# Experts of a DiT block: two slots per instruction, silu in place in PSUM, routing weights spread by DMA

## The chip, the cores and the metric

One core of a Trainium2 chip. The metric is the device time of one execution in microseconds, median over the runs. The core has five engines with instruction queues of their own, which meet through semaphores: TensorE (PE), VectorE (DVE), ScalarE (ACT), GpSimd (POOL) and SyncE (SP, which here issues DMAs).

## What is computed

The program is two adaLN blocks over 8 batches of 512 tokens of width 128: differential attention and a feed-forward net, then a selective scan and a mixture of experts. The change is in the last of these four, and what it has to compute, per batch, is

```python
# x: [512, 128]; h = layernorm(x) * (1 + cb) + sb;  E = 64 experts of F = 64, TOP_K = 8
shared = silu(h @ Ws_up) @ Ws_down
aff = h @ centroids.T
_, idx = top_k(aff + expert_biases, 8)
w = sigmoid(take(aff, idx));  w = w / (sum(w) + 1e-8)
cw = zeros(T, 64).at[arange, idx].add(w)          # routing weights
hid = silu(einsum('td,edf->etf', h, W_up))
routed = einsum('etd,te->td', einsum('etf,efd->etd', hid, W_down), cw)
out = x + gb * (shared + routed)
```

## The kernel before

All 64 experts are computed for every token, and the routing weight, zero for most, is multiplied in between up and down. Two experts of 64 hidden units fill 128 partitions: that is a slot. A batch has 32 slots of experts and one for the shared net, `SLOTS = 33`, each over the batch's 512 tokens. Products are made of float16 pieces: an operand is its rounded value and what the rounding left, and three matmuls (`product`, L1719 to L1721) take high x high, low x high, high x low.

A slot T goes through the engines in this way:

1. PE, up: three matmuls into bank `ub[T % 2]` (L1719 to L1721, rows `ub<-e_hTh`). Then one more, L1750, spreads the two experts' routing weights over the partitions, into `e_cb[T % 2]`, from a selector matrix `sel` and the turned weights `parts`.
2. ACT: silu from the bank into SBUF, `act_u` (L1821).
3. DVE: times the weights in `e_cb`, into `e_hid` (L1913; the shared slot is only scaled, L1915).
4. ACT: rounds it to float16, `hid_h` (L1807, `round_hidden`).
5. POOL: subtracts for the remainder, `hid_l` (L1667, `split_hidden`).
6. PE, down: three matmuls that add to `e_yb` over the batch's 33 slots (rows `e_yb<-hid_h`, `hid_l`).

Each engine's order is written out by hand. PE does up of slot T, then down of slot T - `DOWN_LAG`, 3. ACT does silu of T, then the rounding of T - 1. `hid`, `hid_h` and `hid_l` have `RING = 5` places; `free` gives the semaphore value at which the last user of a place or bank is done.

Between the slots of batch r the next batch b = r + 1 is prepared, at fixed slots: normalising (DVE, L896), turning (PE, `pre_turn`), shift and scale (ACT, `pre_h`, two activations, L1789), affinities (PE, `route`, L1708), bias and top eight (DVE, L1857 to L1884), a sigmoid (ACT, L1796, which loads ACT's table anew, and silu after it once more), division and a doubling copy `cw` (DVE, L1891), turning of the weights (PE, L1714), and their split into two float16 parts (ACT `high`, DVE `split`). Batch r - 1 is finished there too: ACT scales `e_yb` by the gate (`gate_result`), PE turns it back (`turn_back`), DVE adds it to x (`residual`), SP stores it (L1642). `rounds` gives the sequence: a preparation alone, batch 0, a loop over batches 1 to 6, batch 7, a finish.

The mean and variance of all batches' tokens are taken by `token_stats` (L885 to L890) at the start of the stage: of batch 0 first, of the other seven after the first `pre_norm`. `W_SCALE` is a factor 64 on the expert weights.

Of the kernel before, what the change touches and what calls it, by code (L numbers as in the profile page):

```python
# [1557 lines left out]
def experts(nc, d, k, out):  # L1558
# [3 lines left out]
    SLOTS = ET + 1  # L1562
    RING = 5
    DOWN_LAG = 3
    LOW = 2.0 ** 11
    with ExitStack() as ctx:
# [3 lines left out]
        def ps(name):  # L1570
            return ctx.enter_context(nc.psum_tensor(name, [P, 512], F32))

        def sem(name):
# [4 lines left out]
        pick = sb("e_pick", [P, ET, 2], FP16)  # L1578
        sel = sb("sel_e", [P, ET, P], FP16)
# [19 lines left out]
        consts, sel_ready = sem("e_consts"), sem("e_sel_ready")  # L1599
        cent_psum, cent_ready = sem("cent_psum"), sem("cent_ready")  # L1600
        xn_ready, xT_done, hT_ready, aff_done, sig_ready, cw_ready, cwT_done, high_ready, low_read, parts_ready = (
            sem("e_" + n) for n in ("xn_ready", "xT_done", "hT_ready", "aff_done", "sig_ready", "cw_ready", "cwT_done",
                                    "high_ready", "low_read", "parts_ready"))
        biased_ready, top_ready, gate_ready = sem("biased_ready"), sem("top_ready"), sem("gate_ready")
        u_done, c_done, silu_ready, hid_ready, hid_rounded, split_ready, down_done, yg_ready, turned, x_ready, hT_split = (
            sem("e_" + n) for n in ("u_done", "c_done", "silu_ready", "hid_ready", "hid_rounded", "split_ready", "down_done", "yg_ready",
                                    "turned", "x_ready", "hT_split"))
        stored, passed = sem("stored"), sem("e_passed")
        dve_setup, dve_pre = sem("e_dve_setup"), sem("e_dve_pre")
        block = ctx.enter_context(nc.Block())  # L1610

        CREDITS = {silu_ready: RING, hid_ready: RING, split_ready: RING, down_done: RING, yg_ready: 1, turned: 1, x_ready: 1, parts_ready: 2, low_read: 1,
# [3 lines left out]
        def place(T):  # L1616

            return T % (RING - 1) if T < ET else RING - 1

        def bank(T):  # L1620
            return T % 2

        def free(q, T, where):

            before = min(n for n in range(1, SLOTS + 1) if where((T - n) % SLOTS) == where(T))
            return q - before + 1 + RING
# [318 lines left out]
```

## Time and profile before

| | us |
|---|---|
| runs | 1944.62, 1944.66, 1953.48 |
| median | 1944.66 |
| the profiled execution | 1951.15 |
| its span, first to last instruction | 1949.4 |
| of it the expert stage, from its first up matmul | 444.2 |

The profile is of one execution; its time lies 6.5 us over the median, and 1.75 over its own span. "Busy" of a matmul is modelled and overlaps the next one, so starts are the better measure of PE's pace. The mean granted TensorE clock is 0.858 over the span, and 1.00, that is 2.4 GHz, in the expert stage.

### The profile page before, as it was taken

The page shows a single profiled execution, that of the slowest core. Times are in us where ns is not written, and L with a number is a line of the kernel's source. Part 1 is how long each engine was busy: PE and PEld are TensorE (multiplying, and loading weights), DVE is VectorE, ACT ScalarE, POOL GpSimd, SP SyncE. Part 2 cuts the span into 40 slices and gives each one's busy share as a digit, 9 for nine tenths or more (in the row PEclk, how much of TensorE's full clock was granted, in tenths as well). Part 3 has the DMA queues.
Part 4 walks back from the last instruction along what each step waited for, and adds up shares of the span by engine and source line. Part 5 has one row for each costly group of instructions (what it writes and reads, how often), then busy time and mean ns, then how long its engine had stood idle before and what let it go on. Part 6 is the DMA issues. An engine that isn't in the chain of part 4 may idle for free. (4 is left out here: it accounts for less than half of the span.)

```text
span 1949.4 us, 31869 instructions
## 1 busy us (share of the span) xinstructions
PE 1489.7 (76%) x9038; PEld 645.1 (33%) x9101; DVE 1355.2 (70%) x2374; ACT 1105.3 (57%) x1927; POOL 920.6 (47%) x986
## 2 busy tenths in 40 slices
PE   3488888888888888735654767777665999999998
PEld 2133333333333333312441222222222444444443
DVE  3666767686767677556766989989997555555554
ACT  1176666666666667615635444444333777777776
POOL 2033424242424344218853445555431777767776
PEclk7589888888888889867876888788777999999999
DMA  3232212121212221000003000000000000000000
GB/s 93 90 99 58 83 49 81 50 84 52 83 54 77 62 68 43 10 1 0 1 13 75 1 0 0 0 0 0 0 1 0 1 7 5 5 5 5 3 3 11
DMA packets 58378, 62.18 MB, mean 32 GB/s; under 512 B 10284, under 2 KB 43720, under 8 KB 58312
## 3 DMA queue, kind: packets, MB, share of 16 engines
q1 hardware_dynamic: 56872, 59.29, 10.5%
q10 hardware_dynamic: 1440, 2.10, 0.4%
q8 instruction: 30, 0.49, 0.1%
q14 instruction: 36, 0.29, 0.1%
HBM read 33.58 MB, written 27.26 MB: 31 GB/s over the span
## 5 line engine op out<-in xcount | busy, mean ns | idle before, releaser
L854 DVE TENSOR_REDUCE bmax<-p1b 128x4 f32<-128x512 f32 x640 | 414.0, 686 | 179.9 <-PE p1b L617 173.2
L559 ACT ACTIVATE pT<-p2b 128x512 f32<-128x512 f32 x640 | 349.4, 604 | 120.3 <-PE p2b L669 119.2
L1667 POOL TENSOR_TENSOR hid_l<-e_hid,hid_h 128x512 f16<-128x512 f32 x264 | 305.8, 1162 | 137.4 <-ACT hid_h L1807 136.4
L1913 DVE TENSOR_TENSOR e_hid<-act_u,e_cb 128x512 f32<-128x512 f32 x256 | 174.8, 686 | 186.7 <-ACT act_u L1821 154.1
L511 POOL CAST nsp<-qneg 128x16 bf16<-128x16 f32 x64 | 12.6, 197 | 479.3 <-DVE qneg L865 479.3
L1821 ACT ACTIVATE act_u<-ub 128x512 f32<-128x512 f32 x264 | 157.4, 596 | 83.1 <-PE ub L1721 80.1
L683 PE MATMUL ob<-pT,vs 128*32 128x512 f32 (+3 forms) x2048 | 200.7, 478 | 1.3 <-POOL pT L520 1.3
L1528 DVE TENSOR_TENSOR_SCAN hs<-dA,dBx 128x512 f32<-128x512 f32 x128 | 183.4, 1433 | 17.0 <-ACT dA L1434 11.0
L1250 POOL TENSOR_TENSOR ch<-hs,csb 128x512 f32<-128x512 f32 x64 | 81.0, 1266 | 208.7 <-DVE hs L1528 157.2
L1807 ACT ACTIVATE hid_h<-e_hid 128x512 f16<-128x512 f32 x264 | 164.9, 625 | 20.8 <-DVE e_hid L1913 17.8
L669 PE MATMUL p2b<-qs,ks 50*128 50x512 bf16 (+3 forms) x1024 | 136.5, 326 | 52.1 <-ACT pT L559 50.4
L617 PE MATMUL p1b<-ks,qs 48*128 48x128 bf16 (+2 forms) x1792 | 138.4, 263 | 37.1 <-DVE bmax L854 37.0
L1327 PE MATMUL bb<-bcp,sel 96*128 (+1 forms) x128 | 59.6, 467 | 124.7 <-DVE dBx L1519 124.4
L1304 PE MATMUL yb<-ch,ident 128*128 128x512 f32 x256 | 153.1, 702 | 0.5 <-POOL ch L1250 0.5
L520 POOL TENSOR_SCALAR_AFFINE_SELECT pT<-pT 128x1280 f32<-128x1280 f32 (+2 forms) x192 | 145.0, 787 | 11.6 <-ACT pT L559 11.6
L621 PE MATMUL p1b<-causal,identb 128*128 128x512 bf16 x193 | 90.9, 471 | 34.9 <-DVE bmax L854 22.2
L669 PEld LDWEIGHTS p2b<-qs,ks 50*128 50x128 bf16 x1024 | 35.0, 95 | 226.2 <-ACT pT L559 138.8
L1719 PE MATMUL ub<-e_hTh,w_high 128*128 (+1 forms) x264 | 100.7, 382 | 9.6 <-ACT act_u L1821 7.5
L1719 PE MATMUL e_yb<-hid_h,w_high 128*128 128x512 f16 x264 | 100.2, 380 | 8.4 <-POOL hid_l L1667 5.2
L1434 ACT ACTIVATE dA<-dt,nA 128x512 f32 (+1 forms) x128 | 87.7, 713 | 28.0 <-DVE hs L1528 25.1
L1720 PE MATMUL ub<-e_hTl,w_high 128*128 (+1 forms) x264 | 100.6, 381 | 0.0
L1721 PE MATMUL ub<-e_hTh,w_low 128*128 (+1 forms) x264 | 100.6, 381 | 0.0
(252 smaller groups left out, 2836.1 us busy)
## 6 DMA issues: line engine op xcount, KB each, us to landing
q_stacks<-parts SPq DMA_DIRECT2D x96, 128.0 KB
k_stacks<-parts SPq DMA_DIRECT2D x96, 128.0 KB
qs<-q_stacks SPq DMA_DIRECT2D x128, 96.0 KB, 2.2
ks<-k_stacks SPq DMA_DIRECT2D x128, 96.0 KB, 2.2
qs<-nparts SPq DMA_DIRECT2D x128, 4.0 KB
out_dram<-x_tok SPq DMA_DIRECT2D x8, 256.0 KB, 2.3
wmod<-L_wmod SPq DMA_DIRECT2D x2, 384.0 KB, 6.8
w<-L_ffn_W SPq DMA_DIRECT2D x2, 256.0 KB, 5.5
```

The lines of the kernel that those rows point to most:

```text
L520: pool.affine_select(out=block_ap, in_=block_ap, compare_op=ALU.is_ge, fill=0.0, base=0, pattern=[[0, n], [1, P]], channel_multiplier=-1). ...
L559: act.activation(pT[:, g2 % 2, stored(w), :], p2b[bank_of(g2, w)][:, :], ACT.Exp, scale=SCALE).then_inc(exp_done, 1)
L669: mm = pe.matmul(p2b[bank_of(g, 2 * t + j)][:, at:at + S - c * P], ks[rows, slot, head, c * P:(c + 1) * P], qs[rows, slot, head, c * P:S], ...
L683: mm = pe.matmul(ob[32 * m:32 * m + 32, c * P:S], vs[:, a, c, m // 2, :], pT[:, a, u, at:at + n], start=(c == 0), stop=(c == TILES - 1), s ...
L854: dve.tensor_reduce(to, bank, AX, ALU.max).then_inc(first_read, 1)
L1304: pe.matmul(yb[:, :], k.ident[:, :], ch[:, n % CH_RING, :], start=False, stop=(n == N - 1), skip_group_check=True).then_inc(y_acc, 1)
L1528: dve.tensor_tensor_scan(hs[:, n % CH_RING, :], dA[:, n % 4, :], dBx[:, n % 2, :], 0.0, ALU.mult, ALU.add).then_inc(scan_done, 1)
L1667: pool.tensor_tensor(hid_l[:, place(T), :], hid[:, place(T), :], hid_h[:, place(T), :], ALU.subtract).then_inc(split_ready, 1)
L1719: pe.matmul(to, w[0], high, start=start, stop=False, skip_group_check=True)
L1807: act.activation(hid_h[:, place(T), :], hid[:, place(T), :], ACT.Copy).then_inc(hid_rounded, 1)
L1821: act.activation(act_u[:, bank(T), :], ub[bank(T)][:, :], ACT.Silu, scale=1.0 / W_SCALE).then_inc(silu_ready, 1)
L1913: dve.tensor_tensor(hid[:, place(T), :], act_u[:, bank(T), :], cb[bank(T)][:, :], ALU.mult).then_inc(hid_ready, 1)
```

## The change

- *Pairs.* Two slots are one step: 16 pairs and the shared slot, `STEPS = 17`. `ub` is two sets of two neighbouring PSUM banks, and ACT, DVE and POOL work on 1024 columns with one instruction, PE with 12 matmuls per pair. `DOWN_LAG` is 2 steps, `RING` 3.
- *Silu in place.* ACT writes silu over the banks that it reads; DVE reads it there. `act_u` is gone.
- *Weights by transfers.* The turned weights are scaled by ACT into `turned_shares` (64 x 512 f32), SP saves them to a tensor in DRAM, and for each pair loads each expert's row into 64 partitions of `share`, which has four places. The selector, its matmul (L1750), `cb`, the doubling copy and the split into two parts are gone, and with them POOL's and ACT's set-up of the selector.
- *Statistics batch by batch.* `batch_stats(b)` replaces `token_stats` for all: of batch 0 at the start, of batch 1 after the first preparation, then of b + 1 after pair 11. The loop is over batches 1 to 5, and batch 6 is written out, since it has no statistics to take.

The diff, cut to its core (most removed lines can be seen in the kernel above):

```diff
-    SLOTS = ET + 1
-    RING = 5
-    DOWN_LAG = 3
+    PAIRS = ET // 2
+    STEPS = PAIRS + 1
+    SETS = 2
+    RING = 3
+    SHARES = 4
+    DOWN_LAG = 2
+    shares_dram = nc.dram_tensor("shares", [B, E, S], F32).ap()
...
+        turned_shares = sb("turned_shares", [E, S])
+        share = sb("share", [P, SHARES, 2, S])
+        hid = sb("e_hid", [P, RING, 2, S])
+        hid_h, hid_l = sb("hid_h", [P, RING, 2, S], FP16), sb("hid_l", [P, RING, 2, S], FP16)
-        ub = [ps(f"ub{i}") for i in range(2)]
-        cb = [ps(f"e_cb{i}") for i in range(2)]
+        ub = [ps(f"ub{i}", 2) for i in range(SETS)]
...
+        def place(p):
+            return p % RING
+        def pair_set(p):
+            return p % SETS
+        def slots(p):
+            return range(2 * p, min(2 * p + 2, ET + 1))
+        def free(q, p, where):
+            before = min(n for n in range(1, STEPS + 1) if where((p - n) % STEPS) == where(p))
...
+                def save():
+                    b = r + 1
+                    sp.wait_ge(shares_ready, b + 2)
+                    sp.dma_start(shares_dram[b, :, :], turned_shares[:, :]).then_inc(shares_saved, 16)
...
+                if main:
+                    sp.wait_ge(shares_saved, (r + 1) * 16)
+                    for p in range(PAIRS):
+                        before = p - SHARES if p >= SHARES else p - SHARES - 1
+                        if p >= SHARES or post:
+                            sp.wait_ge(hid_ready, r * STEPS + before + 1 + RING)
+                        rows = shares_dram[r, 4 * p:4 * p + 4, :].rearrange("(t a) s -> a t s", a=2)
+                        for a in range(2):
+                            sp.dma_start(share[a * EF:(a + 1) * EF, p % SHARES, :, :],
+                                         rows[a, :, :].partition_broadcast(EF)).then_inc(share_loaded[p % SHARES], 16)
+                        if post and p == DOWN_LAG + SHARES + 2:
+                            store()
+                        if pre and p == PAIRS - 2:
+                            save()
...
+                def split_hidden(r, p):
+                    n = len(slots(p))
+                    pool.wait_ge(hid_rounded, r * STEPS + p + 1)
+                    pool.tensor_tensor(flat(hid_l[:, place(p), 0:n, :]), flat(hid[:, place(p), 0:n, :]), flat(hid_h[:, place(p), 0:n, :]),
+                                       ALU.subtract).then_inc(split_ready, 1)
...
+                def up(p):
+                    pe.wait_ge(hid_ready, free(r * STEPS + p, p, pair_set))
+                    for n, T in enumerate(slots(p)):
+                        mm = product(ub[pair_set(p)][:, n, :], weights(0, T), hTh[:, r % 2, :], hTl[:, r % 2, :], True, True)
+                    mm.then_inc(u_done, 1)
+                def down(r, p):
+                    pe.wait_ge(split_ready, r * STEPS + p + 1 + RING)
+                    if p == 0:
                         pe.wait_ge(yg_ready, r + 1)
+                    for n, T in enumerate(slots(p)):
+                        mm = product(yb[:, :], weights(1, T), hid_h[:, place(p), n, :], hid_l[:, place(p), n, :], T == 0, T == ET)
+                    mm.then_inc(down_done, 1)
...
-                        product(ub[bank(T)][:, :], weights(0, T), hTh[:, r % 2, :], hTl[:, r % 2, :], True, True).then_inc(u_done, 1)
-                            pe.matmul(cb[bank(T)][:, :], sel[:, T, :], parts[:, r % 2, :], start=True, stop=True).then_inc(c_done, 1)
+                    for p in range(STEPS):
+                        up(p)
                         if pre:
-                            for at, f in ((3, pre_turn), (7, route), (20, turn_weights)):
+                            for at, f in ((1, pre_turn), (3, route), (11, turn_weights)):
+                                if p == at:
                                     f()
+                        if p >= DOWN_LAG:
+                            down(r, p - DOWN_LAG)
+                            down(r - 1, p - DOWN_LAG + STEPS)
+                        if post and p == DOWN_LAG + 1:
...
-                def high():
+                def scaled_shares():
                     act.wait_ge(cwT_done, b + 2)
+                    if main:
+                        act.wait_ge(shares_saved, b * 16)
+                    act.activation(turned_shares[:, :], preb[0:E, :], ACT.Copy, scale=W_SCALE).then_inc(shares_ready, 1)
...
+                def round_hidden(r, p):
+                    n = len(slots(p))
+                    q = r * STEPS + p
                     act.wait_ge(hid_ready, q + 1 + RING)
+                    act.wait_ge(down_done, free(q, p, place))
+                    act.activation(flat(hid_h[:, place(p), 0:n, :]), flat(hid[:, place(p), 0:n, :]), ACT.Copy).then_inc(hid_rounded, 1)
...
+                        u = flat(ub[pair_set(p)][:, 0:len(slots(p)), :])
+                        act.wait_ge(u_done, r * STEPS + p + 1)
+                        act.activation(u, u, ACT.Silu, scale=1.0 / W_SCALE).then_inc(silu_ready, 1)
+                        if p:
+                            round_hidden(r, p - 1)
+                            round_hidden(r - 1, STEPS - 1)
                         if pre:
-                            for at, f in ((4, pre_h), (10, sigmoid), (21, high)):
+                            for at, f in ((1, pre_h), (4, sigmoid), (12, scaled_shares)):
+                                if p == at:
...
+            def batch_stats(b):
+                for c in range(TILES):
+                    last = dve.bn_stats(bn[:, c, :], k.x[:, b * TILES + c, :])
+                link(last)
+                for c in range(TILES):
+                    last = dve.bn_aggr(stat[:, c, :], bn[:, c, :])
+                link(last)
+                link(dve.tensor_scalar(var[:, :], stat[:, :, 1], EPS, None, ALU.add))
+                rsqrt_steps(dve, link, var[:, :], half[:, :], rstd[:, :], rtmp[:, :])
...
-                def double():
-                    dve.tensor_copy(cw[:, :, :, :], rest[:, :, :].unsqueeze(2).broadcast_to([P, TILES, 2, E])).then_inc(cw_ready, 1)
-                steps = ((0, pre_norm), (9, bias), (10, largest), (11, strike), (12, mask), (13, chosen), (14, total), (15, share), (16, double))
-                    dve.tensor_tensor(low[E:2 * E, :], preb[E:2 * E, :], lo, ALU.subtract).then_inc(low_read, 1)
...
+                def divide():
+                    dve.tensor_tensor(rest[:, :, :], rest[:, :, :], wsum[:, :].unsqueeze(2).broadcast_to([P, TILES, E]), ALU.mult).then_inc(cw_ready, 1)
+                def next_stats():
+                    batch_stats(b + 1)
+                steps = ((0, pre_norm), (3, bias), (4, largest), (5, strike), (6, mask), (7, chosen), (8, total), (9, divide))
...
+                    for p in range(STEPS):
+                        q = r * STEPS + p
+                        n = len(slots(p))
+                        u, h = flat(ub[pair_set(p)][:, 0:n, :]), flat(hid[:, place(p), 0:n, :])
+                        dve.wait_ge(silu_ready, q + 1)
+                        dve.wait_ge(split_ready, free(q, p, place))
+                        if p < PAIRS:
+                            dve.wait_ge(share_loaded[p % SHARES], (r * USES + p // SHARES + 1) * 32)
+                            dve.tensor_tensor(h, u, flat(share[:, p % SHARES, :, :]), ALU.mult).then_inc(hid_ready, 1)
                         else:
+                            dve.tensor_scalar(h, u, W_SCALE, None, ALU.mult).then_inc(hid_ready, 1)
...
+                        if ahead and p == 11:
+                            next_stats()
                 elif pre:
+                    for _, f in steps:
                         f()
-                            token_stats(dve, setup_link, k, range(1, B))
+                    next_stats()
```

In program order, PE's queue in the middle of a batch. Before, in batch 0, with the waits that stand ahead of an instruction (`ub` is up, `e_cb` the weights, `e_yb` down):

```order
L1750 MATMUL e_cb<-cw_parts,sel_e 128x512 [waits e_hid_ready]
L1719 MATMUL e_yb<-hid_h,w_high 128x512 [waits e_split_ready]
L1720 MATMUL e_yb<-hid_l,w_high 128x512
L1721 MATMUL e_yb<-hid_h,w_low 128x512
L1746 REGISTER_ALU
L1719 MATMUL ub<-e_hTh,w_high 128x512 [waits e_silu_ready]
L1720 MATMUL ub<-e_hTl,w_high 128x512
L1721 MATMUL ub<-e_hTh,w_low 128x512
L1750 MATMUL e_cb<-cw_parts,sel_e 128x512 [waits e_hid_ready]
L1719 MATMUL e_yb<-hid_h,w_high 128x512 [waits e_split_ready]
L1720 MATMUL e_yb<-hid_l,w_high 128x512
L1721 MATMUL e_yb<-hid_h,w_low 128x512
```

The same of the changed kernel, one whole step of its loop:

```order
L1747 MATMUL ub<-e_hTh,w_high 128x512 [waits e_hid_ready]
L1748 MATMUL ub<-e_hTl,w_high 128x512
L1749 MATMUL ub<-e_hTh,w_low 128x512
L1747 MATMUL ub<-e_hTh,w_high 128x512
L1748 MATMUL ub<-e_hTl,w_high 128x512
L1749 MATMUL ub<-e_hTh,w_low 128x512
L1747 MATMUL e_yb<-hid_h,w_high 128x512 [waits e_split_ready]
L1748 MATMUL e_yb<-hid_l,w_high 128x512
L1749 MATMUL e_yb<-hid_h,w_low 128x512
L1747 MATMUL e_yb<-hid_h,w_high 128x512
L1748 MATMUL e_yb<-hid_l,w_high 128x512
L1749 MATMUL e_yb<-hid_h,w_low 128x512
```

The matmul `e_cb` has gone, and six down matmuls wait at one time for one value of `e_split_ready`, POOL's. The wait of up is now for DVE's product (`e_hid_ready`), since the bank is read until then, instead of for silu.

ACT's queue, before, two slots' worth and a bit:

```order
L1821 ACTIVATE act_u<-ub 128x512 [waits e_hid_ready,e_u_done]
L1807 ACTIVATE hid_h<-e_hid 128x512 [waits e_down_done,e_hid_ready]
L1821 ACTIVATE act_u<-ub 128x512 [waits e_hid_ready,e_u_done]
L1807 ACTIVATE hid_h<-e_hid 128x512 [waits e_down_done,e_hid_ready]
L1821 ACTIVATE act_u<-ub 128x512 [waits e_hid_ready,e_u_done]
```

and changed, two pairs' worth and a bit:

```order
L1846 ACTIVATE ub<-ub 128x1024 [waits e_u_done]
L1833 ACTIVATE hid_h<-e_hid 128x1024 [waits e_down_done,e_hid_ready]
L1846 ACTIVATE ub<-ub 128x1024 [waits e_u_done]
L1833 ACTIVATE hid_h<-e_hid 128x1024 [waits e_down_done,e_hid_ready]
L1846 ACTIVATE ub<-ub 128x1024 [waits e_u_done]
```

The sequence is the same, silu of one step before the rounding of the step before it, with twice the columns.

SP's queue at the start of the stage, changed (before it held only the stores of results):

```order
L1650 DMA shares<-turned_shares 64x512 [waits e_shares_ready]
L1664 DMA share<-shares 64x2x512 [waits shares_saved]
L1664 DMA share<-shares 64x2x512 x7
L1664 DMA share<-shares 64x2x512 [waits e_hid_ready]
L1664 DMA share<-shares 64x2x512
L1664 DMA share<-shares 64x2x512 [waits e_hid_ready]
```

The save of batch 0's weights stands ahead of the first loads, and from the fifth pair on each load of a place waits for the product four pairs earlier.

## Rows read from the trace of the kernel before

**Rows 1.** The page of the profiled execution, its first line

```profile
span 1949.4 us, 31869 instructions
```

**Rows 2.** Window of the expert stage: busy PE, PEld, DVE, ACT, POOL; clock, DMA, GB/s

```profile
1505.20:1949.40 444.20, 422.12 (x1984) 194.20 (x1984) 239.96 (x454) 333.01 (x579) 313.61 (x271) 1.00 0.02 5
```

**Rows 3.** Groups by form, 1505 to 1949.4: busy us, mean ns, idle before, what ended it

```profile
L1667 POOL TENSOR_TENSOR hid_l<-e_hid,hid_h 128x512 f16<-128x512 f32 x264 | 305.8, 1162 | 137.4 <-ACT hid_h L1807 136.4
L1913 DVE TENSOR_TENSOR e_hid<-act_u,e_cb 128x512 f32<-128x512 f32 x256 | 174.8, 686 | 186.7 <-ACT act_u L1821 154.1 <-POOL hid_l L1667 25.0 <-PE e_cb L1750 5.0
L1807 ACT ACTIVATE hid_h<-e_hid 128x512 f16<-128x512 f32 x264 | 164.9, 625 | 20.8 <-DVE e_hid L1913 17.8 <-PE e_yb L1721 2.3
L1821 ACT ACTIVATE act_u<-ub 128x512 f32<-128x512 f32 x264 | 157.4, 596 | 83.1 <-PE ub L1721 80.1 <-DVE e_hid L1913 2.0
...
L1821 ACT ACT_TABLE_LOAD x8 | 10.3, 1283 | 0.1
...
L1789 ACT ACTIVATE e_hT<-e_preb,mod 128x512 f32<-128x512 f32 x7 | 5.4, 772 | 0.0
```

**Rows 4.** Timeline of the middle of a batch: start us, duration us, engine, line

```profile
1700.82 1.16 POOL L1667 TENSOR_TENSOR hid_l<-e_hid,hid_h 128x512 f16<-128x512 f32 x1 [0.56 <-ACT hid_h L1807]
...
1702.04 0.39 PE L1719 MATMUL e_yb<-hid_h,w_high 128*128 128x512 f16 x1
...
1703.12 0.38 PE L1721 MATMUL ub<-e_hTh,w_low 128*128 x1
...
1703.54 0.60 ACT L1821 ACTIVATE act_u<-ub 128x512 f32<-128x512 f32 x1
...
1704.03 0.62 ACT L1807 ACTIVATE hid_h<-e_hid 128x512 f16<-128x512 f32 x1
...
1705.50 0.38 PE L1719 MATMUL e_yb<-hid_h,w_high 128*128 128x512 f16 x1
...
1707.01 0.38 PE L1719 MATMUL e_yb<-hid_h,w_high 128*128 128x512 f16 x1
...
1707.49 0.62 ACT L1807 ACTIVATE hid_h<-e_hid 128x512 f16<-128x512 f32 x1
...
1708.19 1.16 POOL L1667 TENSOR_TENSOR hid_l<-e_hid,hid_h 128x512 f16<-128x512 f32 x1 [0.79 <-ACT hid_h L1807]
```

**Rows 5.** Wide instructions of other stages, by source line: min/median/max ns

```profile
L267 ACT ACTIVATE gate_a<-psum_g x1: 1024/1024/1024, 22.3 to 22.3; 128x1024 f32<-128x1024 f32 x1
...
L1242 POOL TENSOR_TENSOR w_low<-w_experts,w_high x8: 2182/3108/3114, 1060.7 to 1438.3; - x5, 128x1056 f16<-128x1056 f32 x3
...
L529 POOL TENSOR_TENSOR og<-og,o x8: 2337/2362/2368, 214.5 to 839.6; 128x1024 f32<-128x1024 f32 x8
```

**Rows 6.** Timeline at the start of the expert stage

```profile
1486.26 3.62 ACT L1777 ACTIVATE sel_e<-e_pick 128x4096 f16<-128x4096 f16 x1
...
1487.09 1.09 PE L1699 MATMUL e_preb<-ident,e_xn 128*128 128x128 f32 x4 [4.84 <-DVE e_xn L896]
...
1491.27 1.97 PE L1708 MATMUL routeb<-centT,e_hT 128*128 128x64 f32 x8 [3.09 <-ACT e_hTh L1789]
...
1497.31 0.42 DVE L1857 TENSOR_TENSOR biased<-routeb,ebias 128x256 f32<-128x256 f32 x1
...
1502.18 1.11 PE L1714 MATMUL e_preb<-ident,cw 128*128 128x128 f32 x4 [8.94 <-DVE cw L1891]
...
1507.59 0.69 DVE L1913 TENSOR_TENSOR e_hid<-act_u,e_cb 128x512 f32<-128x512 f32 x1 [2.48 <-ACT act_u L1821]
```

**Rows 7.** DMA issues of the page: count, KB each, us from issue to landing

```profile
out_dram<-x_tok SPq DMA_DIRECT2D x8, 256.0 KB, 2.3
```

**Rows 8.** 2 us windows in the attention stage, columns as in rows 2

```profile
108.00:110.00 2.00, 1.30 (x12) 0.51 (x12) 1.52 (x3) 2.00 (x5) 2.00 (x4) 1.00 0.88 255
...
220.00:222.00 2.00, 0.77 (x16) 0.43 (x17) 1.88 (x4) 0.00 (x0) 0.00 (x0) 0.98 0.47 136
222.00:224.00 2.00, 1.86 (x11) 0.94 (x11) 1.88 (x3) 0.00 (x0) 0.00 (x0) 0.50 0.52 171
```

More of the change, by code:

```diff
@@ L1577, in experts @@
         centT = sb("centT", [P, E])
-        pick = sb("e_pick", [P, ET, 2], FP16)
-        sel = sb("sel_e", [P, ET, P], FP16)
+        bn = sb("e_bn", [P, TILES, 6])
+        stat = sb("e_stat", [P, TILES, 2])
+        var, half, rstd, rtmp = (sb(n, [P, TILES]) for n in ("e_var", "e_half", "e_rstd", "e_rtmp"))
         xn = sb("e_xn", [P, TILES, D])
@@ L1613, in experts @@
                    biased_ready: 1, top_ready: 1, aff_done: 1, cwT_done: 1}
         LOADS = 2 * 16
[L1616 to L1625, printed above, removed]
+        def place(p):
[4 more added lines that the diff above has]
+            return range(2 * p, min(2 * p + 2, ET + 1))
@@ L1638, in _, with step, store @@
         @block.sync
         def _(sp):
-            with sp.Fori(0, B) as r:
-                sp.wait_ge(x_ready, r + 2)
-                sp.dma_start(out[r, :, :].rearrange("(i p) d -> p i d", p=P), k.x[:, bass.ds(r * TILES, TILES), :]).then_inc(stored, 16)
+            def step(r, pre, main, post, ahead):
+                def save():
+                    b = r + 1
+                    sp.wait_ge(shares_ready, b + 2)
+                    sp.dma_start(shares_dram[b, :, :], turned_shares[:, :]).then_inc(shares_saved, 16)
+                def store():
+                    sp.wait_ge(x_ready, r + 1)
+                    sp.dma_start(out[r - 1, :, :].rearrange("(i p) d -> p i d", p=P), k.x[:, bass.ds((r - 1) * TILES, TILES), :]).then_inc(stored, 16)
+                if main:
[12 more added lines that the diff above has]
+                            save()
+                elif pre:
+                    save()
+                else:
+                    store()
@@ L1643, in _ @@
+            rounds(sp, step)
             sp.wait_ge(stored, B * 16)
@@ L1648, in _, with step @@
                 pool.sem_inc(s, n)
-            pool.memset(pick[:, :, :], 0.0).then_inc(consts, 1)
-            pool.wait_ge(consts, 1)
-            for a in range(2):
-                for base, fill in ((0, W_SCALE), (E, W_SCALE / LOW)):
-                    view = pick[:, :, a]
-                    pool.affine_select(out=view, in_=view, compare_op=ALU.not_equal, fill=fill, base=-base - a,
-                                       pattern=[[-2, ET]], channel_multiplier=1).then_inc(consts, 1)
-                    pool.wait_ge(consts, 2 + 2 * a + (1 if base else 0))
-            def step(r, pre, main, post):
+            def step(r, pre, main, post, ahead):
                 def split_h():
@@ L1679, in step @@
                 else:
-                    split_hidden(r - 1, SLOTS - 1)
+                    split_hidden(r - 1, STEPS - 1)
             rounds(pool, step)
@@ L1690, in _, with step @@
             pe.wait_ge(cent_ready, 1)
-            def step(r, pre, main, post):
+            def step(r, pre, main, post, ahead):
                 b = r + 1
@@ L1711, in turn_weights @@
                 def turn_weights():
+                    pe.wait_ge(loaded, LOADS)
                     pe.wait_ge(cw_ready, b + 1)
                     for c in range(TILES):
-                        mm = pe.transpose(preb[:, c * P:(c + 1) * P], cw[:, c, :, :].rearrange("p a e -> p (a e)"), k.ident[:, :])
+                        mm = pe.transpose(preb[0:E, c * P:(c + 1) * P], rest[:, c, :], k.ident[:, :])
                     mm.then_inc(cwT_done, 1)
@@ L1763, in step @@
                 else:
-                    for T in range(SLOTS - DOWN_LAG, SLOTS):
-                        down(r - 1, T)
+                    for p in range(STEPS - DOWN_LAG, STEPS):
+                        down(r - 1, p)
                     turn_back()
```

145 lines of the change are left out of this document (44 added, 101 removed).

## The prediction

> **What bounds the kernel now.** I read four views, from coarse to fine. The window over the expert stage [rows 2] comes first: of its 444.2 us TensorE is busy in 422.1 at granted clock 1.00 (2.4 GHz), and no other engine is above 333.0. That is 22.8% of the span [rows 1], and the only stage that the change touches. The groups [rows 3] then show idle time of DVE, ACT and POOL that is nearly all spent waiting for the engine ahead (154.1, 80.1 and 136.4 us), so the chain PE, ACT, DVE, ACT, POOL, PE has air in it. The timeline of three slots [rows 4] gives the pace: the first down matmul of one slot starts at 1705.50, of the next at 1707.01. These 1.51 us hold seven matmuls (three up, one that spreads the weights, three down), 0.2155 us each; an instruction's own 0.38 us is 0.165 us longer than that pitch. TensorE sets the pace; the rest is to be read as latency.
>
> That latency has a loop in it, which is slack now. ACT does silu of slot T+1 before it rounds slot T; POOL takes slot T from ACT; PE multiplies it down, and only then does up of slot T+4, whose end lets ACT go on. Handoffs from [rows 4]: matmul end 1703.50 to silu 1703.54 (0.04); silu 1703.54 to the next ACT instruction 1704.03 (0.49 of its 0.60, they overlap by 0.11); rounding's end 1708.11 to POOL 1708.19 (0.08); POOL's end 1701.98 to the down matmul 1702.04 (0.06). The loop is 0.49 + 0.63 + 0.08 + 1.16 + 0.06 + six matmuls 1.29 + 0.165 + 0.04 = 3.92 us for three slots (lag 3), 1.31 a slot against TensorE's 1.51. It doesn't bind.
>
> What is left of 444.2: 264 slots at 1.51 are 398.6; 2.4 pass before the first product (1505.2 to 1507.6, [rows 6]); the end (rounding, POOL, three down matmuls, gate, turning back, residual, and 2.3 for the store [rows 7]) is about 7. The other 36.2 are what the seven prepared batches put between slots, 5.2 each.
>
> **The change, part by part.** *TensorE's work*: the weight-spreading matmul goes, 256 of them at 0.2155 = 55 us. A pair costs 12 pitches, 2.59 us, where two slots cost 3.02. Were TensorE still the bound, that would be the gain.
>
> *The same loop, with pairs.* All in it is now twice as wide, and the lag is two pairs. PE's order is up(p), down(p-2), up(p+1), down(p-1); ACT's is silu(p+1), then rounding(p). So: up(p+1) ends, silu(p+1), rounding(p), POOL(p), down(p), up(p+3). That is one loop for two pairs. Its terms:
> - silu, 1024 wide, from PSUM: 1.02 by the one row of that width [rows 5], less the overlap 0.11: 0.91. Its result goes to PSUM, for which there is no row; below I allow 0.86, 1024 columns at the 0.84 ns that a column costs from 512 to 1024 with no fixed part, above 1.19, two narrow ones; I take the row of equal width.
> - rounding: 0.625 [rows 3] plus what 512 further columns cost in [rows 5], 1.024 - 0.596 = 0.43: 1.06.
> - POOL's subtraction: the same operation and types, 1056 wide, took 2.182 at least [rows 5]; 512 wide 1.162. That is 1.87 ns a column, 2.12 for 1024. Upper bound here: the f32 sum of that width, 2.36.
> - down and up: 12 matmuls, 2.59, and 0.165.
> - handoffs: 0.04 + 0.08 + 0.06 = 0.18.
> The sum is 0.91 + 1.06 + 2.12 + 2.59 + 0.165 + 0.18 = 7.02 us for two pairs: **3.51 a pair, where two slots took 3.02**. TensorE then waits 0.92 us per pair at the split of the pair to be multiplied down. DVE's product is not in the loop: twice 0.686 at most, 1.37, begins at 1.1 after its up ends and is done at about 2.5, and the rounding that wants it can't start before 3.51 + 0.9.
>
> POOL's price is where rule and rows have to be weighed. The eight rows of [rows 5] range from 2.18 to 3.11 us, and in the scan stage DVE was busy beside them. With 3.0 instead of 2.12 the pair costs 3.95 and the change 60 us more. The Trainium skill (GPSIMD Engine Reference, 1. Specifications) says that GpSimd shares its SBUF interfaces with VectorE, and that they contend when the DVE instruction has two SBUF inputs or a 2-port mode. By it the product would stay clear of POOL, since one input is PSUM. The present product is also of one PSUM and one SBUF input and POOL's mean beside it is 1162, so 2.12 is what I take.
>
> *A batch*: 16 wide steps and one narrow. Half the sum of 17 loops, less one narrow piece of each kind (silu 0.42, rounding 0.43, POOL 0.96, down and up 0.645 each, 3.10): (17 x 7.02 - 3.10)/2 = 58.1.
>
> *What is put between steps.* ACT has two activations of 0.77 for the next batch, a sigmoid of 0.4 between two table loads of 1.283 [rows 3], a copy of 0.6, a gate of 0.67; PE turns back in 0.6: 6.4 us. A piece in one of two interleaved loops costs half its length in the mean, 3.2; the present 5.2 is the upper bound. I take 4.1; the last batch has 0.6. The next batch's statistics are new in the loop, some 4 us of short DVE instructions after pair 11. DVE idles 3.51 - 1.37 = 2.1 a pair, and the rounding of pair 12 wants its product 2.0 later than DVE would have it: hidden. Uncovered, they would cost about 2 us a batch.
>
> *The start.* ACT's 3.62 of spreading the selector go: it ended at 1489.88, the transpose ahead of it at 1488.18, so 1.7 are won. The statistics of 28 tiles go from DVE's way: affinities ended at 1493.24, their bias was added at 1497.31 [rows 6]; now at 1491.7. From there to the turning of the weights were 4.87, less the doubling copy 0.47: 1496.1. Turn 1.11, scaled copy 0.64: 1497.8. New is a trip through DRAM: a save of 128 KB, a load of two times 256 KB. A 256 KB store lands in 2.3 [rows 7]; save 2.4, loads between 2.3 and 4.6, I take 3.4: first product at 1503.6 instead of 1507.6.
>
> *Later loads* have four places: a load is issued when the product four pairs earlier is done and wanted 4 x 3.51 - 1.4 = 12.6 us later. 512 KB in 3.51 are 149 GB/s, where two microseconds in the attention stage show 255 GB/s [rows 8]. Hidden.
>
> **The sum.** Seven batches at 58.1 + 4.1, one at 58.7: 494.1. The end is 7 and one more for a wide last pair, 8. 1503.6 + 494.1 + 8 = 2005.7, a span 56.3 longer than 1949.4 [rows 1]. The profiled execution took 1951.15, 1.75 more than its span and 6.5 more than the median; 2005.7 + 1.75 - 6.5 = **2001**, against 1944.66.
>
> **The rivals.**
> - *TensorE still sets the pace* (the other side). A batch is 16.5 x 2.59 = 42.7, plus 5.2: seven of 47.9, one of 42.7, and 8 give 386; 1503.6 + 386 + 1.75 - 6.5 = 1885. It needs a loop of 5.17. Break-even: 445.8 - 8 - 7 x 4.1 - 0.6 = 408.5 in eight batches, 51.1 each, a loop of 6.19, 0.83 shorter than mine. Only POOL could give so much, by a wide subtraction of 1.29; the 2.182 at 1056 wide speaks against it. Chance 0.08.
> - *The two cancel*, within 0.5%: 0.04.
> - *TensorE's clock falls.* It now pauses 1.85 us in each 7.02. In the attention stage the clock was 0.98 while PE was busy 0.77 of 2.00 us, and 0.50 (1.2 GHz) in the 2 us after [rows 8]; but with 1.30 of 2.00 busy it was 1.00. Mine has 1.47 of 2. At the low level a pair is 5.17: if it holds for a fifth of the stage, 0.2 x 1.66 x 135 = 45 us more, 2046. The Trainium skill (TensorE: Matmul & The Clock Gate, A second HAM failure mode: psum-queue depth-cycling) says that short idle times between groups of matmuls, as they cycle through PSUM banks, make the clock swing. The present stage shows none of it, at 95% busy. Chance 0.14.
> - *Shares come late.* For a landing at 15 us instead of 12.6, a pair costs 0.6 more, 77 us: 2078. Against it stand 2.3 us for 256 KB. Chance 0.06.
> - My forecast: 0.68.
>
> **How the numbers follow.** A measurement here tells about 0.5% from no change. Bounds of the forecast's own terms over 135 pairs: silu at 0.86 takes 11 off, extras of 3.2 another 6: 1984. POOL at 2.36 adds 16, extras of 5.2 another 8, silu at 1.19 another 12: 2037 together. The range takes in the clock's case up to a fifth: 1980 to 2046. Slower 0.68 + 0.14 + 0.06 = 0.88, same 0.04, faster 0.08.
>
> **What would show it.** In the profile after: groups of wide silu near 1.02, rounding 1.06, POOL 2.12 us; 128 pairs at 3.5 us from down to down; PE idle before the first e_yb matmul of a pair, released by POOL's hid_l, about 100 us in all; DVE's product released by silu and hardly by a share's DMA; the clock at 1.00; first product near 1503.6. The prediction is wrong if PE's idle time is released by something else, or if wide POOL instructions cost far less than twice the narrow ones.

## The result and the profile after

| | median us | runs | ratio to before, 95% interval |
|---|---|---|---|
| before | 1945.71 | 4 | |
| changed | 2015.67 | 4 (2009.38 to 2023.99) | 1.0353 [1.0307, 1.0400] |

The change makes the kernel 70.0 us slower. The profiled execution of it took 2009.38 us; its page and the window of the expert stage from the first product on, to be read beside [rows 1] and [rows 2] (busy PE, PEld, DVE, ACT, POOL; clock, DMA share, GB/s):

```profile
span 2007.6 us, 30486 instructions
```

```profile
1493.60:2007.60 514.00, 385.06 (x1716) 165.13 (x1716) 270.73 (x431) 297.56 (x320) 288.31 (x143) 0.97 0.53 135
```

TensorE was busy 95% of the stage before, and is busy 75% of a longer one now. The stages ahead of the experts are the same code in both, and still their last instruction (DVE's residual of the scan, L1496) starts at 1480.7 before and at 1469.0 here; in the eleven kernels profiled below it lies between 1470.6 and 1485.0. So spans are not to be subtracted. From that residual to the end it is 468.7 us before and 538.6 now, 69.9 more, which is the difference of the medians.

The groups of the stage by form, from 1498 us on, beside [rows 3] (busy us, mean ns, idle before, what ended it):

```profile
L1693 POOL TENSOR_TENSOR hid_l<-e_hid,hid_h 128x1024 f16<-128x1024 f32 x128 | 271.3, 2124 | 217.4 <-ACT hid_h L1833 217.4
L1949 DVE TENSOR_TENSOR e_hid<-ub,share 128x1024 f32<-128x1024 f32 x126 | 153.7, 1224 | 226.8 <-ACT ub L1846 218.7 <-issue 4.9 <-DVE rest L1920 1.5
L1833 ACT ACTIVATE hid_h<-e_hid 128x1024 f16<-128x1024 f32 x127 | 133.2, 1049 | 11.2 <-DVE e_hid L1949 11.2
L1846 ACT ACTIVATE ub<-ub 128x1024 f32<-128x1024 f32 x126 | 127.2, 1009 | 193.0 <-PE ub L1749 192.3
L1747 PE MATMUL e_yb<-hid_h,w_high 128*128 128x512 f16 x264 | 104.0, 394 | 108.4 <-POOL hid_l L1693 108.3
...
L1920 DVE TENSOR_TENSOR rest<-rest,sig 128x256 f32<-128x256 f32 x7 | 15.8, 2252 | 0.0
```

The row of L1747 has most of the lost time: PE sits idle for 108.4 us before the first down matmul of a pair, all but 0.1 of it until POOL's subtraction has ended. The wide instructions cost what rows of their width had shown: POOL 2124 ns, silu in place 1009, rounding 1049. The last row is one that I hadn't seen coming.

The list of waits of the stage (engine, line, what for: us, times, longest) says the same from the waiting side; DVE and ACT wait for the engine ahead of them in the loop:

```profile
POOL hid_l L1693 <- ACT hid_h L1833: 234.1, 120, 16.8
DVE e_hid L1949 <- ACT ub L1846: 218.7, 95, 5.0
ACT ub L1846 <- PE ub L1749: 193.2, 107, 4.7
...
PE e_yb L1747 <- POOL hid_l L1693: 108.3, 87, 2.3
```

One turn of the loop in the timeline, beside [rows 4]:

```profile
1502.25 0.38 PE L1749 MATMUL ub<-e_hTh,w_low 128*128 128x512 f16 x1
...
1502.66 1.01 ACT L1846 ACTIVATE ub<-ub 128x1024 f32<-128x1024 f32 x1 [1.04 <-PE ub L1749]
1503.58 1.05 ACT L1833 ACTIVATE hid_h<-e_hid 128x1024 f16<-128x1024 f32 x1
...
1504.71 2.13 POOL L1693 TENSOR_TENSOR hid_l<-e_hid,hid_h 128x1024 f16<-128x1024 f32 x1 [0.89 <-ACT hid_h L1833]
...
1506.89 0.39 PE L1747 MATMUL e_yb<-hid_h,w_high 128*128 128x512 f16 x1 [0.25 <-POOL hid_l L1693]
...
1509.28 0.38 PE L1749 MATMUL ub<-e_hTh,w_low 128*128 128x512 f16 x1
```

Up of one pair ends at 1502.63, silu follows after 0.03, the rounding of the pair before it at 1503.58, POOL at 1504.71, down at 1506.89, as soon as POOL is done, and up of two pairs later ends at 1509.66: 7.03 us for two pairs.

### The profile page after: what moved, and what is told of

It is laid out like the page before. It is cut to its first block and busy times, and to the rows that moved or that the text cites. A ratio compares the mean times of both kernels' runs of the same rounds, so it can differ in the third digit from the quotient of the medians.

```text
span 2007.6 us, 30486 instructions
## 1 busy us (share of the span) xinstructions
PE 1453.0 (72%) x8845; PEld 612.3 (30%) x8845; DVE 1377.9 (69%) x2300; ACT 1067.2 (53%) x1670; POOL 894.3 (45%) x853
## 5 line engine op out<-in xcount | busy, mean ns | idle before, releaser
L1693 POOL TENSOR_TENSOR hid_l<-e_hid,hid_h 128x1024 f16<-128x1024 f32 (+1 forms) x136 | 280.5, 2068 | 234.1 <-ACT hid_h L1833 234.1
L1949 DVE TENSOR_TENSOR e_hid<-ub,share 128x1024 f32<-128x1024 f32 x128 | 156.1, 1224 | 232.2 <-ACT ub L1846 218.7
L1846 ACT ACTIVATE ub<-ub 128x1024 f32<-128x1024 f32 (+1 forms) x136 | 133.8, 984 | 195.8 <-PE ub L1749 195.1
L683 PE MATMUL ob<-pT,vs 128*32 128x512 f32 (+3 forms) x2048 | 196.1, 471 | 1.3 <-POOL pT L520 1.3
L1747 PE MATMUL e_yb<-hid_h,w_high 128*128 128x512 f16 x264 | 104.0, 394 | 108.4 <-POOL hid_l L1693 108.3
L1833 ACT ACTIVATE hid_h<-e_hid 128x1024 f16<-128x1024 f32 (+1 forms) x136 | 139.1, 1024 | 14.6 <-DVE e_hid L1949 14.6
L621 PE MATMUL p1b<-causal,identb 128*128 128x512 bf16 x256 | 103.8, 436 | 21.7 <-issue 10.6
L1747 PE MATMUL ub<-e_hTh,w_high 128*128 (+1 forms) x264 | 103.2, 391 | 7.2 <-DVE e_hid L1949 7.2
L1748 PE MATMUL e_yb<-hid_l,w_high 128*128 128x512 f16 x264 | 103.4, 392 | 0.0
L1749 PE MATMUL e_yb<-hid_h,w_low 128*128 128x512 f16 x264 | 103.2, 391 | 0.0
```

The source lines that it names most:

```text
L683: mm = pe.matmul(ob[32 * m:32 * m + 32, c * P:S], vs[:, a, c, m // 2, :], pT[:, a, u, at:at + n], start=(c == 0), stop=(c == TILES - 1), s ...
L1693: pool.tensor_tensor(flat(hid_l[:, place(p), 0:n, :]), flat(hid[:, place(p), 0:n, :]), flat(hid_h[:, place(p), 0:n, :]), ALU.subtract).the ...
L1747: pe.matmul(to, w[0], high, start=start, stop=False, skip_group_check=True)
L1748: pe.matmul(to, w[0], low, start=False, stop=False, skip_group_check=True)
L1833: act.activation(flat(hid_h[:, place(p), 0:n, :]), flat(hid[:, place(p), 0:n, :]), ACT.Copy).then_inc(hid_rounded, 1)
L1949: dve.tensor_tensor(h, u, flat(share[:, p % SHARES, :, :]), ALU.mult).then_inc(hid_ready, 1)
```

## The experiments

Times of a group share one chip and its runs of the kernel before. "Stage" is from the scan's last residual to the end in the profiled run: 468.7 before, 538.6 changed. "Falls" counts how often in that run the granted clock went from 1.00 to 0.50 for a few microseconds between the first pairs and the end of the stage; what that costs is read under e3.

| run | median us | ratio to before | stage us | falls |
|---|---|---|---|---|
| *before, beside the first four* | 1950.29 | | | |
| e1_lag3 | 1908.21 | 0.9788 [0.9753, 0.9823] | 432.8 | 1 |
| e2_act_order | 1993.39 | 1.0209 [1.0186, 1.0233] | 514.0 | 2 |
| e5_pool_half | 1962.65 | 1.0066 [1.0048, 1.0084] | 478.4 | 3 |
| e6_lag3_stats | 1893.16 | 0.9699 [0.9680, 0.9719] | 412.4 | 0 |
| *before, beside the next four* | 1950.18 | | | |
| a_again | 2023.36 | 1.0376 [1.0353, 1.0400] | 542.1 | 8 |
| e3_stats_start | 1999.04 | 1.0247 [1.0229, 1.0266] | 521.2 | 2 |
| e4_shares_once | 2018.94 | 1.0364 [1.0341, 1.0386] | 538.1 | 6 |
| e7_slots | 1899.05 | 0.9745 [0.9725, 0.9766] | 417.0 | 0 |
| *before, beside the last three* | 1945.54 | | | |
| e6_again | 1895.75 | 0.9737 [0.9710, 0.9765] | 412.4 | 0 |
| e8_lag4_stats | 1896.27 | 0.9738 [0.9711, 0.9764] | 409.9 | 0 |
| e9_pool_halves | 1990.96 | 1.0231 [1.0201, 1.0261] | 512.0 | 6 |

The first profile of the changed kernel (538.6) has 6 falls, the kernel before none.

**e1_lag3.** The loop passes once in three pairs.

```diff
-    RING = 3
+    RING = 5
-    DOWN_LAG = 2
+    DOWN_LAG = 3
-            return p % RING
+            return p % (RING - 1) if p < PAIRS else RING - 1
```

> The changed kernel with down three pairs behind up instead of two (and five places for hid, hid_h, hid_l instead of three, so that no place is short). Theory, the loop: silu 1.01, rounding 1.05, POOL 2.12, twelve matmuls and handoffs, 7.0 us, now pass once in three pairs, 2.34 a pair; TensorE's 2.59 is longer and sets the pace again. About 0.9 us less for each of 135 pairs: 1890 to 1925 us, PE's idle time before e_yb released by POOL falls from 108 us to under 20. Rival, the wide instructions, the silu in place or the transfers slow the stage by themselves: the time stays within 1% of the changed kernel's 2010 to 2016.

1908.21: 2.1% faster than before, where the change was 3.5% slower, by its lag and the places that go with it. The places alone aren't it: in the changed kernel ACT's rounding, which needs a free place, waits only for DVE's product (the row of L1833), never for PE. The row of the down matmul in it:

```profile
L1747 PE MATMUL e_yb<-hid_h,w_high 128*128 128x512 f16 x264 | 100.4, 380 | 4.7 <-POOL hid_l L1693 3.9 <-ACT e_yg L1838 0.8
```

The wait for POOL has shrunk from 108.3 to 3.9 us. The rival, that wide instructions, silu in place or transfers make the change slower by themselves, falls: all three are still in this kernel.

**e5_pool_half.** One term of the loop made smaller, with PE's work kept: `hid_l` of the second slot isn't made, and `hid_h` is multiplied in its place.

> The changed kernel, but POOL subtracts only the first slot of each pair (512 columns), and the down products of the second slot take the rounded value in place of the remainder: part of the computation is left out. TensorE's work is the same. Theory: POOL's instruction in the loop falls from 2.12 to 1.16 us, the loop by 0.96, the pair by 0.48, times 128: 48 to 61 us less, about 1950 to 1965 us. Rival, ScalarE or the bank wait limits the pace: less than 15 us change.

POOL's instruction is 0.97 us shorter, and from pair 6 to pair 10 of a batch POOL's starts are 2.59 + 3.47 = 6.06 us apart for two pairs instead of 2.60 + 4.43 = 7.03: the term counts in full, one half per pair, as the loop of two pairs says. The stage is 60.2 us shorter, some 5 of it because the clock falls three times instead of six.

**e2_act_order.** ACT rounds pair p-1 first, then does silu of p.

```diff
-                        u = flat(ub[pair_set(p)][:, 0:len(slots(p)), :])
-                        act.wait_ge(u_done, r * STEPS + p + 1)
-                        act.activation(u, u, ACT.Silu, ...)
                         if p:
                             round_hidden(r, p - 1)
                         elif post:
                             round_hidden(r - 1, STEPS - 1)
+                        u = flat(ub[pair_set(p)][:, 0:len(slots(p)), :])
+                        act.wait_ge(u_done, r * STEPS + p + 1)
+                        act.activation(u, u, ACT.Silu, ...)
```

> The changed kernel with ScalarE's two instructions of a step exchanged: it rounds pair p-1 before it does silu of pair p, lag two as in the change. Theory: silu of the next pair leaves the loop, and with it the wait for the next pair's up; the loop is now up, silu 1.01, DVE 1.22, rounding 1.05, POOL 2.12, down, up of the third pair after it, with handoffs 8.6 us for three pairs, 2.87 a pair instead of 3.5. About 0.6 us less for each of 135 pairs: 1915 to 1945 us. Rival, the order on ScalarE is of no account since it idles a third of the stage: within 1% of 2010 to 2016; or slower, since silu now stands behind a rounding that waits for DVE.

A miss: the stage is 24.6 us shorter, not some 80. The loop that I had in mind is gone, but the exchange makes another, which I had not looked for. Its timeline:

```profile
1708.72 1.23 DVE L1949 TENSOR_TENSOR e_hid<-ub,share 128x1024 f32<-128x1024 f32 x1 [2.52 <-ACT ub L1850]
...
1709.97 1.06 ACT L1833 ACTIVATE hid_h<-e_hid 128x1024 f16<-128x1024 f32 x1 [1.29 <-DVE e_hid L1949]
...
1710.94 1.01 ACT L1850 ACTIVATE ub<-ub 128x1024 f32<-128x1024 f32 x1
...
1711.98 1.22 DVE L1949 TENSOR_TENSOR e_hid<-ub,share 128x1024 f32<-128x1024 f32 x1 [1.26 <-ACT ub L1850]
```

Rounding waits for DVE's product, silu of the next pair stands behind the rounding, and the next product waits for that silu: 1711.98 - 1708.72 = 3.26 us a pair, hardly less than the old loop's 3.5. That is the pace of most pairs of this kernel.

**a_again, e3_stats_start, e4_shares_once.** The changed kernel again; the statistics of batches 1 to 7 taken in one piece after the first preparation; and only the first four loads of shares made.

```diff
-                        if ahead and p == 11:
-                            next_stats()
...
-                    next_stats()
+                    token_stats(dve, setup_link, k, range(1, B))
```

> The changed kernel once more, as the measure for the three beside it: 2009 to 2024 us as before.

> The changed kernel, lag two, with the statistics of batches 1 to 7 in one piece after the first preparation instead of batch by batch after pair 11. Theory: in the trace of the changed kernel the statistics take DVE 6 us, the product of pair 12 waits for them and the rounding of it for the product (11.2 us in 6 times): 8 to 14 us less, after 1 to 3 us more at the start. Rival (my prediction's step: the statistics are hidden): 0 to 3 us more.

> The changed kernel, but only the first four pairs of batch 0 load their routing weights; all later products take what lies in the four places: 248 of 256 loads and the right weights are left out. Theory: transfers are hidden and disturb nobody: within 0.5% of the changed kernel beside it. Rival: 135 GB/s into SBUF slow the engines' accesses or the loads hold products up: more than 1% faster.

The transfers cost nothing that can be told: 2018.94 beside 2023.36, and a stage of 538.1 beside the 538.6 of the changed kernel's profile with as many falls of the clock, with 0.04 of the DMA engines' time instead of 0.51.

e3 gains more than even the corrected expectation, 24.3 us of the median and 20.9 of the stage. A batch, from one narrow product to the next in the trace, takes 61.2 us in it, and 64.9 in the changed kernel. But these 3.7 us are two things, which POOL's starts pair by pair tell apart. From pair 11 to pair 15 they follow in 6.01 + 2.44 + 4.58 + 2.08 us in the changed kernel and in 4.00 + 3.03 + 4.00 + 2.08 in e3: 2.0 us, the statistics. And after pair 5 the next start comes 6.61 us later in the changed kernel and 4.94 in e3: 1.7 us, a fall of the clock.

The statistics first. Where their time goes in the changed kernel, at pair 11 and 12 of a batch:

```profile
1729.12 2.12 POOL L1693 TENSOR_TENSOR hid_l<-e_hid,hid_h 128x1024 f16<-128x1024 f32 x1 [2.30 <-ACT hid_h L1833]
...
1730.70 0.57 DVE L1876 TENSOR_SCALAR e_var<-e_stat 128x4 f32<-128x4 f32 x1
...
1732.15 2.13 POOL L1693 TENSOR_TENSOR hid_l<-e_hid,hid_h 128x1024 f16<-128x1024 f32 x1 [0.91 <-ACT hid_h L1833]
...
1732.31 1.98 DVE L68 SCALAR_TENSOR_TENSOR e_rstd<-e_rtmp,e_rstd 128x4 f32<-128x4 f32 x1
...
1735.77 2.36 DVE L1949 TENSOR_TENSOR e_hid<-ub,share 128x1024 f32<-128x1024 f32 x2 [0.29 <-DVE e_rstd L68]
1737.02 1.06 ACT L1833 ACTIVATE hid_h<-e_hid 128x1024 f16<-128x1024 f32 x1 [1.92 <-DVE e_hid L1949]
1738.16 2.12 POOL L1693 TENSOR_TENSOR hid_l<-e_hid,hid_h 128x1024 f16<-128x1024 f32 x1 [3.88 <-ACT hid_h L1833]
```

DVE's instruction on 4 elements at 1732.31 (two SBUF inputs, 0.16 us where POOL is idle) takes 1.98 and ends at 1734.29, POOL's at 1734.28; the one at 1730.70 (one SBUF input; 0.17 in the first statistics of the stage) ends at 1731.27, POOL's at 1731.24. Each waits for the running POOL instruction to end. So the statistics take 6.2 us (1729.26 to 1735.47) instead of 4, and the product that stands behind them starts at 1735.77, with the next pair's right after it; ACT's rounding, which waits for it, starts at 1737.02, and POOL at 1738.16, after 3.88 us idle. In all, from 1498 us on, roundings wait 11.2 us for DVE's product in six places; e3 has one such wait, of 4.3.

The clock then. The same batch around pair 5, first in windows (columns as in [rows 2]), then PE's first down matmuls after the pause:

```profile
1706.00:1708.00 2.00, 0.34 (x2) 0.00 (x0) 1.78 (x10) 1.92 (x3) 1.62 (x1) 1.00 0.35 99
1708.00:1710.00 2.00, 1.44 (x4) 0.58 (x5) 2.00 (x2) 0.35 (x1) 2.00 (x2) 0.64 0.77 227
1710.00:1712.00 2.00, 2.00 (x7) 0.66 (x5) 0.86 (x1) 0.00 (x0) 0.58 (x1) 0.51 0.76 202
1712.00:1714.00 2.00, 2.00 (x11) 0.94 (x10) 0.00 (x0) 0.97 (x2) 0.00 (x0) 1.00 0.32 95
```

```profile
1703.58 0.39 PE L1747 MATMUL e_yb<-hid_h,w_high 128*128 128x512 f16 x1 [1.67 <-POOL hid_l L1693]
...
1708.56 0.61 PE L1747 MATMUL e_yb<-hid_h,w_high 128*128 128x512 f16 x1 [2.21 <-POOL hid_l L1693]
1708.96 0.63 PE L1748 MATMUL e_yb<-hid_l,w_high 128*128 128x512 f16 x1
...
1713.03 1.01 ACT L1846 ACTIVATE ub<-ub 128x1024 f32<-128x1024 f32 x1 [4.67 <-PE ub L1749]
```

PE has paused 1.67 us and, after twelve matmuls, 2.21 more, around ACT's sigmoid and its two table loads. Then the granted clock is 0.50 (1.2 GHz), the matmuls start 0.43 us apart instead of 0.22, and ACT waits 4.67 us for the end of up. In the changed kernel this happens in each of batches 1 to 6, in a_again in these and twice in batch 0. In e3 the same pauses stand in batches 1 to 6 too (the first of them 1.5 to 1.7 us, the second 2.2, in both kernels), but the clock falls after those of one batch only, and once in batch 0; the batch with the fall takes 62.8 us, the others 61.2. So of e3's 20.9 us, beside a_again, some 12 are the statistics, six times 2.0, and some 10 are six falls fewer, less 0.6 for a later first product. Why e3's clock falls more rarely after the same pauses is open. Nor is it the length of one pause: behind the statistics PE pauses 2.32 us once a batch, and the clock stays at 1.00.

What the statistics' instructions show beside POOL's is also to be read off the routing's, which have two SBUF inputs of 256 columns, in three kernels with POOL instructions of 1.15, 1.16 and 2.12 us (first e5_pool_half, then e7_slots, POOL's row ahead; the third, L1920 at 2252, stands above):

```profile
L1693 POOL TENSOR_TENSOR hid_l<-e_hid,hid_h 128x512 f16<-128x512 f32 x136 | 157.0, 1154 | 297.4 <-ACT hid_h L1833 297.4
...
L1920 DVE TENSOR_TENSOR rest<-rest,sig 128x256 f32<-128x256 f32 x7 | 9.0, 1282 | 0.0
```

```profile
L1693 POOL TENSOR_TENSOR hid_l<-e_hid,hid_h 128x512 f16<-128x512 f32 x264 | 303.5, 1161 | 89.8 <-ACT hid_h L1833 74.4
...
L1920 DVE TENSOR_TENSOR rest<-rest,sig 128x256 f32<-128x256 f32 x7 | 5.1, 731 | 0.0
```

**e9_pool_halves.** All the work at lag two, POOL's in two instructions per pair, down of the first slot released by the first.

```diff
+                    for i in range(n):
+                        ins = pool.tensor_tensor(hid_l[:, place(p), i, :], hid[:, place(p), i, :], hid_h[:, place(p), i, :], ALU.subtract)
+                        ins.then_inc(split_ready if i == n - 1 else split_first, 1)
```

> The changed kernel at lag two with all of its work, but POOL subtracts a pair in two instructions of one slot each, and TensorE multiplies the first slot down when the first is done. Theory: the first slot's down starts 1.0 us earlier and the second's is released 2.3 us after the rounding; the loop is 0.5 us shorter, the pair 0.25, 34 us in all; and DVE's instructions with two SBUF inputs, which ended with POOL's 2.12 us instructions, wait for 1.16 us instructions instead, up to 10 us more in the statistics: 1970 to 1992 us. Rival: only the sum of POOL's time counts, which rises from 2.12 to 2.3 us: 0 to 12 us slower than 2010 to 2024.

1990.96, a ratio 1.2% and 1.4% under the two of the changed kernel, and a stage of 512.0 with six falls, 26.6 us shorter than the changed kernel's with as many: two narrow instructions on an engine in the loop, the first of which releases work, are faster here than a wide one, though they cost more in sum.

**e6_lag3_stats, e7_slots, e8_lag4_stats, e6_again.** Versions that beat both: lag three with the statistics in one piece; the same without pairs (one slot per instruction, `SETS = 4` single banks, lag of four slots, silu in place and transfers as in the change); lag four pairs.

> Lag three as in the run before, and the statistics of batches 1 to 7 taken in one piece after the first preparation instead of batch by batch between the pairs. Theory: at lag three TensorE sets the pace and the statistics between pairs, which hold up the product of pair 12 for some 2 us in each of six batches, cost little or nothing beyond slack: 0 to 15 us faster than with lag three alone, 1885 to 1915 us, and the fastest version. Rival: no difference from lag three alone, or slower by what the long piece costs at the start, 1 to 5 us.

> The part with the transfers without the pairs: routing weights by DMA and silu in place as in the change, but each instruction does one slot of 512 columns, four banks of one slot, lag of four slots, statistics in one piece after the first preparation. Theory: the loop is 0.49 + 0.63 + 0.08 + 1.16 + 0.06 + 1.29 + 0.2, 3.9 us for four slots, 0.98 a slot against TensorE's six matmuls, 1.29, which set the pace: 264 times 0.22 less than before, 1885 to 1915 us, about as lag three with pairs; so that wide instructions as such gain nothing here. Rival: the fixed cost of twice as many instructions on ScalarE and VectorE matters, over 1% slower than lag three with pairs.

> As the fastest so far (lag three, statistics in one piece), with lag four pairs. Theory: at lag three TensorE's 2.59 us a pair are longer than the loop's 2.34 already, so lag four gains at most the places where preparation of the next batch uses up the margin: 0 to 10 us faster than 1893. Rival: the loop still costs time at lag three, more than 1% faster.

> Lag three with statistics in one piece once more, as the measure for the lag of four beside it: 1889 to 1897 us.

e6_lag3_stats is 3.0% and 2.6% under before in its two groups, faster than any run of both kernels. 300 us of its steady work:

```profile
1539.10:1839.10 300.00, 286.47 (x1365) 134.16 (x1364) 174.83 (x251) 237.61 (x258) 227.63 (x114) 1.00 0.75 183
```

TensorE is busy 95% again, at clock 1.00, and a batch takes 48.0 us (55.2 before). In e1, which differs from it by the statistics alone, a batch takes 51.2: at the lag of three too they cost their 3.2 us. A lag of four gains nothing in the medians (1896.27 beside 1895.75), and 2.5 us in the stage. Without pairs it is 1899.05. Its ratio, 0.9745, lies 0.0046 from e6's 0.9699, and e6's own second measurement, 0.9737, lies 0.0038 from it, so medians hardly tell them apart; the stages are 417.0 and, twice, 412.4. So the pairs are worth about 5 us, and the 51.7 us that e7 is shorter than before come with the transfers, the silu in place and the deeper lag. By the sum they are the 256 spreading matmuls, 256 x 0.2155 = 55 us of TensorE; no run takes out only these.

## Why the prediction held, and where it was off

- *The loop of two pairs*: 7.02 predicted, 7.03 in the timeline. Its terms: silu 1.02 (1.01), rounding 1.06 (1.05), POOL 2.12 (2.12). PE's idle time released by POOL: about 100 said, 108.3 found. e1 and e5 show that it is this loop, and that it counts once in two pairs. This part was right as a mechanism, not by luck.
- *POOL undisturbed by the product*: right. It is DVE that is disturbed, by the same sharing, in its other instructions. By the rule of the Trainium skill that the prediction names (GPSIMD Engine Reference, 1. Specifications) those with two SBUF inputs contend, and these rows agree: 2252 ns for an instruction that takes 0.42 beside an idle POOL. I used the rule for POOL's price alone.
- *A batch without the statistics*: 62.2 predicted, 61.2 in e3 where the clock doesn't fall.
- *A step that failed*: "DVE idles 3.51 - 1.37 = 2.1 a pair, and the rounding of pair 12 wants its product 2.0 later than DVE would have it: hidden." The statistics take 6.2 us, not 4, and aren't hidden: 2.0 us in each of six batches, 12 in the stage. That is the price that the prediction gave for them uncovered, "about 2 us a batch".
- *The other*: "the clock at 1.00". The rival *TensorE's clock falls* came true in part, beside the forecast: six falls, each of about the 1.66 us that the prediction has for one pair at the low level, some 10 us in all. Together these two are 22 us, more than the 13.6 by which 56.3 was short of 69.9; the start adds 1.8 (below), and against them stand batches that are otherwise 1.0 us shorter than forecast each, 7 in all, and some 3 us elsewhere. So that 2001 lies within 1% of the measured 2015.67 is in part luck.
- *The start*: first product 24.7 us after the scan's residual, 22.9 predicted, 26.9 before. In the timeline the load is issued at 1488.65 and the product starts at 1493.64, 5.0 later, where I had taken 3.4; that is the start of the stage, and the DMA rows of the page:

```profile
1485.67 0.59 ACT L1826 ACTIVATE turned_shares<-e_preb 64x512 f32<-64x512 f32 x1 [4.76 <-PE e_preb L1742]
...
1488.65 6.84 SPq L1664 DMA_DIRECT2D share<-shares  x9
...
1493.64 1.22 DVE L1949 TENSOR_TENSOR e_hid<-ub,share 128x1024 f32<-128x1024 f32 x1 [5.29 <-DMA share<-shares]
```

```profile
share<-shares SPq DMA_DIRECT2D x256, 256.0 KB, 4.0
...
shares<-turned_shares SPq DMA_DIRECT2D x8, 128.0 KB, 2.3
```

A load of 256 KB lands in 4.0 us, not the 2.3 of a store of that size [rows 7], and in e4, which makes only the first eight, in 5.3; the save in 2.3, where 2.4 was taken. Later loads are hidden, as predicted (e4).
- *The clock*: 0.97 over the window. The low level shows in the mean of PE's first down matmuls too, 394 ns instead of 380 as in e1. By TensorE: Matmul & The Clock Gate of the Trainium skill (A second HAM failure mode: psum-queue depth-cycling), short idle times between groups of matmuls make the clock swing. The trace agrees behind PE's pauses of 1.67 and 2.21 us, and not elsewhere: the other pairs pause up to 1.7 us in every 7.0 too, once 2.32, and the clock stays at 1.00.

## What to carry to other kernels

Making instructions wider and fewer lengthens every term of a dependence loop; before doing it, write down the loop that goes from the consumer's matmul back through all engines, in each engine's program order, and divide by the lag in steps. If that is more than the bounding engine's work per step, raise the lag in the same edit: here the same change was 3.5% slower at a lag of two pairs and 2.1% faster at three. An in-order engine's second instruction per step belongs to the loop too, and exchanging the two may only make another one.

## What was not expected of the hardware

DVE instructions with two SBUF inputs, and some with one, do not slow down in proportion beside a POOL instruction, but stand until it ends: 0.42 us became 2.25 in the mean beside POOL instructions of 2.12 us, 1.28 beside 1.15, and 0.73 in the kernel of single slots, where it begins 0.7 to 0.8 us after POOL's. One of them:

```profile
1715.07 2.12 POOL L1693 TENSOR_TENSOR hid_l<-e_hid,hid_h 128x1024 f16<-128x1024 f32 x1 [4.49 <-ACT hid_h L1833]
1715.21 2.27 DVE L1920 TENSOR_TENSOR rest<-rest,sig 128x256 f32<-128x256 f32 x1
```

It ends at 1717.48, 0.29 after POOL's. So do all of the kind: in the twelve profiles other than e2's, each instruction of L1916, L1920 and L1928 (by the changed kernel's lines) that begins while POOL's runs, 21 in a kernel, and 19 in e9, ends 0.28 to 0.29 us after POOL's, however long before it began; those on 4 elements end 0.02 to 0.03 after it. The kernel before has them too, at 0.70 us in the mean for the same line. Long POOL instructions thus stretch short DVE work, and where in its step an instruction falls decides it: in e2, with POOL's instructions of 2.12, the same line took 0.42, as it began in the last 0.11 us of them. DVE's reduction and top eight, which read one SBUF input, are not slowed, and the product, with one input in PSUM, isn't either.

The clock is the other thing. It fell after PE's pauses of 1.5 to 1.7 and 2.2 us, with twelve matmuls between them, in each of batches 1 to 6 of the changed kernel, and in one of the same six of e3, whose pauses are as long. A profile of the changed kernel with eight falls has a stage 3.5 us longer than one with six.
